# Query weights in two halves by heads, and three weight splits moved into the unit loops of both attentions

## The chip, the cores and the metric

The kernel runs on one core of a Trainium2 chip. The metric is the device time of one execution in microseconds (us), as the median of several runs; lower is better. All times below come from one profiled execution, in us from the start of its span, unless a sentence says otherwise.

## The reference

The program is two transformer layers over a batch of 4 sequences of 256 tokens with 256 features. Layer 0 first mixes a graph into the input: similarities of a 64-wide context, a sigmoid, and a mask that keeps the top 30% of each row. Then come attention (16 heads of 128, 4 key heads, rotary embedding) and a mixture of 8 experts with the top two picked per token. Layer 1 first does a cross attention on the same context, then attention (32 heads of 64, 8 key heads, no rotary embedding) and again 8 experts. Cut to what the change concerns, an attention is:

```
q, k, v = x @ wq, x @ wk, x @ wv        # wq: 256 x 2048, wk and wv: 256 x 512
probs   = softmax(causal(q @ k.T / sqrt(hd)))
out     = (probs @ v) @ wo              # wo: 2048 x 256
```

## The kernel before, in words

Everything lies in one program for the five engines, which are ordered by semaphores alone. The two attentions are built by the same function, `front_phase`, with a `Layer` that holds their sizes.

**Weights.** The products with the attention's weights are made from two parts of each operand, a high part (rounded to the matmul's format) and a low part (what the rounding left), three matmuls for each product (`TERMS`). The four weight matrices lie side by side in a 128-partition tile of 10,240 columns and are handled in five pieces of 2,048 columns (`PIECES`, `PIECE`): piece 0 is the key and value weights, pieces 1 and 2 the query weights, pieces 3 and 4 the output weights. Before the change the query weights are laid out by rows of the contraction: piece 1 has rows 0 to 127 for all 2,048 query columns, piece 2 rows 128 to 255. So each query needs both. `split_high` (L181) lets ScalarE (ACT) copy a piece into its high part and raises `w_hi`; `split_low` (L187) lets GpSimd (POOL) or VectorE (DVE) subtract the high part from the raw piece and raises the piece's own semaphore in `w_lo`.

**Units.** A unit is a pair of heads of one sequence: 8 units for each sequence in layer 0, 16 in layer 1. Each engine runs a hand-written order of its own over the units `u`. For TensorE (PE) step `u` is: `scores(u)`, `queries(u + 2)`, now and then a graph transpose, the transposes of the next sequence (`turn_rows`, L411), keys and value rows of it, then `turn(u - 2)` (transposes of the probabilities, L469), `values(u - 3)` and `output(u - 4)` (the product with the output weights, L507). `project` (L415 to L427) makes keys and queries; before the matmuls it waits for piece 0, and for the first unit of a sequence for pieces 1 and 2 also. `output` waits for pieces 3 and 4 at the first unit of a sequence.

ACT's step: exponentials of unit `u` (L587), now and then normalizing the rows of the next sequence (L559), copies of the turned probabilities (L595) and the high part of unit `u - 3`'s result (L627). DVE's step: the low part of a result (L967), row maxima (L955), the reciprocals of the sums (L963), taking the next queries out of PSUM (L932 to L937). POOL's step: `divide(u - 1)` (L736, the probabilities times the reciprocals), `rope` of the queries of `u + 2` in layer 0 (L743), in steps 1 and 2 a `split_low` of piece 3 and of piece 4, and `coefficients` of the next sequence at step 3 (L713 to L729), which ACT's normalizing waits for.

**Ahead of the loop in layer 0.** DVE picks the top of the first sequence's similarities in ten rounds (L841, L846), applies the threshold (L856, two instructions, each with two inputs in SBUF), mixes the graph into x (L865, L868) and computes the row scales. PE turns the graph between (L402). Meanwhile ACT splits pieces 0 to 2, scales x for the mix (`blend`, L650), splits pieces 3 and 4, and normalizes. POOL subtracts pieces 0 to 2.

**Ahead of the loop in layer 1.** ACT splits pieces 0 to 2, then normalizes the first sequence (L559), makes its features' high part (L571), then splits pieces 3 and 4. DVE subtracts pieces 0 to 2 and then makes the features' low part (L915), on which PE's first keys wait (L426).

```
            for u in range(G + Y_AT + 3):
                if 1 <= u < G + 1:
                    divide(u - 1)
                if u + 2 < G:
                    rope("Q", u + 2)
                if u in (1, 2):
                    split_low(nc, g, nc.gpsimd, lay.n, PIECE_Q + u - 1)
                for c in range(NB):
                    if c and u == lay.due("M", c):
                        coefficients(c)
```

Of the kernel before, what the change touches and what calls it, by code (L numbers as in the profile page):

```python
# [23 lines left out]
P = 128  # L24
# [3 lines left out]
KB = D // P  # L28
# [20 lines left out]
NXS = (NE + 1) * NB * S // P  # L49

QW, KW = 2048, 512
OB = QW // P
WK0, WV0, WO0 = KB * QW, KB * (QW + KW), KB * (QW + 2 * KW)
WA = WO0 + OB * D
PIECE = KB * 2 * KW
# [119 lines left out]
def high_weights(g, first, n):  # L175
    if first >= WO0:
        return g["whi_o"][:, first - WO0:first - WO0 + n]
    return g["whi_qkv"][:, first:first + n]
# [8 lines left out]
def split_low(nc, g, engine, n, p):  # L187
    engine.wait_ge(g["w_hi"], n * len(PIECES) + p + 1)
    at = slice(PIECES[p], PIECES[p] + PIECE)
    engine.tensor_tensor(g["wlo"][:, at], g["wraw"][:, at], high_weights(g, PIECES[p], PIECE).bitcast(F32), ALU.subtract).then_inc(g["w_lo"][p], 1)  # L190


def front_phase(nc, g, sem, scratch, lay):
# [3 lines left out]
    tag, hd, U, KU = f"a{lay.n}", lay.hd, lay.units, lay.kunits  # L197
# [8 lines left out]
    def weights(part, first, n):  # L206
        return high_weights(g, first, n) if part == 0 else g["wlo"][:, first:first + n]
# [109 lines left out]
    w_rd = sem(f"{tag}_w_rd")  # L317
    psQ, psS, psT, psO, psW = [bank[0], bank[7]], bank[1:3], bank[3:5], bank[5], bank[6]
    PIECE_Q, PIECE_O = 3, 5
    CH = 10  # L320

    def ready(*job):
# [4 lines left out]
    with nc.Block() as block:  # L327
# [21 lines left out]
        def _(pe):  # L349
            def enter(*job):  # L350
                if ring.uses(*job):
                    pe.wait_ge(q_free[ring.bank(*job)], ring.uses(*job))
                return psQ[ring.bank(*job)]
# [60 lines left out]
            def project(job, b, columns, first):  # L414
                ps = enter(*job)  # L415
                pe.wait_ge(yb_lo, b + 1)
                pe.wait_ge(q_free[ring.bank("X", b)], ring.uses("X", b) + 1)
                pe.wait_ge(g["w_lo"][0], lay.n + 1)
                if first == 0:
                    for p in range(1, PIECE_Q):  # L420
                        pe.wait_ge(g["w_lo"][p], lay.n + 1)
                for i in range(columns // P):
                    for k in range(KB):
                        at = (WK0 + k * KW if job[0] == "K" else k * QW) + first + i * P
                        for wp, xp in TERMS:
                            mm = nc.tensor.matmul(ps[:, i * S:(i + 1) * S], weights(wp, at, P), yb[b % 2][xp][:, k, :],  # L426
                                                  start=(k == 0 and wp + xp == 0), stop=(k == KB - 1 and wp == 1))  # L427
                mm.then_inc(q_full[ring.bank(*job)], 1)

            def keys(b, n):  # L430
                project(("K", b, n), b, 2 * hd, 2 * n * hd)

            def queries(u):
                project(("Q", u), u // U, 2 * hd, 2 * (u % U) * hd)
# [60 lines left out]
            def output(u):  # L495
                b, at = divmod(u, U)
                pe.wait_ge(o_lo, u + 1)
                if at == 0:
                    if b >= 1:
                        pe.wait_ge(w_rd, b)  # L500
                    for p in range(PIECE_Q, PIECE_O):
                        pe.wait_ge(g["w_lo"][p], lay.n + 1)
                for t in range(TS):
                    for i in range(HB):
                        c = at * HB + i
                        for wp, xp in TERMS:
                            mm = nc.tensor.matmul(psW[:, t * D:(t + 1) * D], oT[u % 3][xp][:, i * S + t * P:i * S + (t + 1) * P],  # L507
                                                  weights(wp, WO0 + c * D, D),
                                                  start=(c == 0 and t == 0 and wp + xp == 0),
                                                  stop=(c == OB - 1 and wp == 1), skip_group_check=True)  # L510
                mm.then_inc(out_mm, 1)
# [9 lines left out]
            for u in range(G + Y_AT + 3):  # L521
# [15 lines left out]
                for c in range(NB):  # L537
                    at = u - (c + 1) * U
# [14 lines left out]
        def _(act):  # L553
            def normalize(b):
                act.wait_ge(chain, CH * (b + 1))
                for t in range(TS):
# [95 lines left out]

            if lay.n == 0:
                graph_start()
                for p in range(PIECE_Q):
                    split_high(nc, g, act, 0, p)
                blend(0)
                for p in range(PIECE_Q, PIECE_O):
                    split_high(nc, g, act, 0, p)
            if lay.n == 1:  # L660
                for p in range(PIECE_Q):
                    split_high(nc, g, act, 1, p)
            normalize(0)
            features(0)
            if lay.n == 1:
                for p in range(PIECE_Q, PIECE_O):
                    split_high(nc, g, act, 1, p)
            for u in range(G + Y_AT + 2):
                if u < G:
# [15 lines left out]
                for c in range(NB):  # L685
                    at = u - (c + 1) * U
# [15 lines left out]
        def _(pool):  # L702
            half = con[:, C_HALF:C_HALF + TS]

            def coefficients(b):
                mean, var = mv[:, b * TS:(b + 1) * TS, 0], mv[:, b * TS:(b + 1) * TS, 1]
                c = [coef[:, i, :] for i in range(10)]
                done = b * CH
                pool.wait_ge(means, TS * (b + 1))
# [61 lines left out]
            if lay.n == 0:  # L771
                pool.wait_ge(con_in, 16)
                nc.gpsimd.memset(zero[:, 0:D], 0.0).then_inc(zeroed, 1)
                nc.gpsimd.tensor_copy(zero[:, D:XW], con[:, C_DUM:C_DUM + 1]).then_inc(zeroed, 1)
                pool.wait_ge(stats, 2 * NT + 1)
                nc.gpsimd.tensor_tensor(gq[:, 1, :], gq[:, 0, :], con[:, C_HALF:C_HALF + NT], ALU.pow).then_inc(rstd, 1)
                for p in range(PIECE_Q):
                    split_low(nc, g, nc.gpsimd, 0, p)
            pool.wait_ge(chain, 4)
            nc.gpsimd.tensor_tensor(coef[:, 10:12, :], coef[:, 0:5:4, :],  # L780
# [4 lines left out]
            for u in range(G + Y_AT + 3):  # L785
                if 1 <= u < G + 1:
                    divide(u - 1)
                if u + 2 < G:
                    rope("Q", u + 2)
                if u in (1, 2):  # L790
                    split_low(nc, g, nc.gpsimd, lay.n, PIECE_Q + u - 1)
                for c in range(NB):
                    if c and u == lay.due("M", c):
                        coefficients(c)
                    for n in range(KU):
                        if u == lay.due("K", c, n):
                            rope("K", c, n)
                for c in range(NB):
                    at = u - (c + 1) * U
                    if at == Y_AT:  # L800
                        mean_squares(c)
                    if at == Y_AT + 2:
                        send(c)

        @block.vector
        def _(dve):
# [255 lines left out]
            if lay.n == 0:  # L1062
                rounds(1, 1, 3)
            if lay.n == 1:
                for p in range(PIECE_Q):
                    split_low(nc, g, nc.vector, 1, p)
            features(0)
            take("K", 0, 0)
# [4 lines left out]
            for u in range(G + Y_AT + 3):  # L1073
                b, at = divmod(u, U)
# [20 lines left out]
                for c in range(NB):  # L1095
                    at = u - (c + 1) * U
# [781 lines left out]
```

## Time and profile before

| | us |
|---|---|
| median of 3 runs | 1278.33 (1277.94 to 1278.52) |
| profiled execution, its own time | 1275.28 |
| span of the profiled execution | 1273.5 |
| PE busy | 1090.3 (86%) |
| DVE busy | 704.4 (55%) |
| ACT busy | 626.2 (49%) |
| POOL busy | 409.8 (32%) |

The span reaches from the first to the last instruction; the profiled execution's own time has 1.8 us more around it. Busy times are sums over the whole span, and the stages in it have different limits, so what the change is worth has to be read in the stages that it touches: 0 to about 110 us (layer 0's attention, start) and about 645 to 705 us (layer 1's). In a line of the timeline, the bracket at the end is how long the engine had been idle and whose result ended that.

### The profile page before, as it was taken

To read this page: it belongs to the slowest core of one execution; us is meant where nothing else is said; L and a number is where in the kernel's file an instruction comes from. 1 tells how busy PE (TensorE), PEld (TensorE's weight loads), DVE (VectorE), ACT (ScalarE), POOL (GpSimd) and SP (SyncE) were. 2 spreads that over 40 slices of the span, in tenths; PEclk is the share of its full clock that TensorE was granted. 3 is DMA by queue.
4 is the path that set the end of the run, shared out by engine and by line. 5 is a ranking of instruction groups with operands and counts; after the bars stand their busy time and mean duration, and the time that the engine had idled before them with its cause. 6 is when DMAs were issued, how large, how long until landed. Compare 5 with 4: busy or idle time off the path is not lost. (4 is left out here: it accounts for less than half of the span.)

```text
span 1273.5 us, 21717 instructions
## 1 busy us (share of the span) xinstructions
PE 1090.3 (86%) x6440; PEld 755.2 (59%) x6440; DVE 704.4 (55%) x2497; ACT 626.2 (49%) x1797; POOL 409.8 (32%) x599
## 2 busy tenths in 40 slices
PE   3569889898399991888958999999995899999994
PEld 2458778796266560333336777777774566666652
DVE  5899988673224544798755547455553123332333
ACT  6235545554244331787956677676773332222221
POOL 3274555543200232443207344344443100000132
PEclk9989999999699995698979999999998899999997
DMA  9970000004281218000000000000014524040013
GB/s 321 291 212 2 1 18 1 18 17 199 62 312 54 102 64 315 4 1 1 1 1 1 2 2 19 1 5 14 2 43 190 169 126 197 2 191 9 17 46 133
DMA packets 38640, 100.77 MB, mean 79 GB/s; under 512 B 3008, under 2 KB 31488, under 8 KB 35840
## 3 DMA queue, kind: packets, MB, share of 16 engines
q1 hardware_dynamic: 34784, 89.13, 20.0%
q0 software_dynamic: 3744, 10.24, 2.3%
q8 instruction: 58, 0.95, 0.3%
q14 instruction: 54, 0.44, 0.1%
HBM read 67.03 MB, written 32.33 MB: 78 GB/s over the span
## 5 line engine op out<-in xcount | busy, mean ns | idle before, releaser
L1245 PE MATMUL bank<-ring,e_xsT 128*128 x552 | 263.1, 599 | 0.8 <-ACT e_xsT L1286 0.4
L587 ACT ACTIVATE a_p<-a_p,a_nmax 128x128 f32<-128x128 f32 (+1 forms) x384 | 170.1, 444 | 168.3 <-DVE a_nmax L955 168.0
L736 POOL TENSOR_TENSOR a_p<-a_p,a_rinv 128x256 f32<-128x256 f32 x192 | 154.9, 828 | 241.7 <-DVE a_rinv L963 241.3
L1319 DVE TENSOR_TENSOR e_hid<-e_up,bank 128x256 f32<-128x256 f32 x138 | 58.1, 421 | 238.5 <-ACT e_up L1293 180.0
L1293 ACT ACTIVATE e_up<-bank 128x256 f32<-128x256 f32 x138 | 53.0, 384 | 267.5 <-PE bank L1245 267.4
L1219 POOL DMA_INDIRECT ys<-rows,e_home x46 | 44.2, 961 | 362.0 <-DVE rows L1328 361.1
L1245 PEld LDWEIGHTS bank<-ring,e_xsT 128*128 128x128 f32 x552 | 105.0, 192 | 77.1 <-issue 70.4
L955 DVE CUSTOM_DVE_ANT_0 a_p<-bank,con 128x128 f32<-128x128 f32 (+1 forms) x384 | 115.8, 353 | 47.9 <-issue 47.5
L426 PE MATMUL bank<-a_yb,whi_qkv 128*128 128x256 f32 x640 | 134.7, 307 | 8.3 <-DVE a_yb L915 4.6
L1264 PE MATMUL bank<-ring,e_hidT 128*128 x552 | 141.8, 380 | 0.0
L426 PEld LDWEIGHTS bank<-a_yb,whi_qkv 128*128 128x128 f32 x640 | 102.9, 195 | 33.0 <-issue 23.3
L967 DVE TENSOR_TENSOR a_oT<-bank,a_oT 128x256 fp32r<-128x256 f32 (+1 forms) x96 | 49.1, 512 | 120.5 <-ACT a_oT L627 120.1
L460 PE MATMUL bank<-a_kT,a_qT 64*128 64x256 f32 (+3 forms) x768 | 107.9, 345 | 3.0 <-POOL a_qT L743 1.9
L507 PE MATMUL bank<-whi_o,a_oT 128*128 128x256 f32 x512 | 108.8, 308 | 0.0
L1264 PEld LDWEIGHTS bank<-ring,e_hidT 128*128 128x128 f32 x552 | 94.2, 190 | 7.2
L595 ACT ACTIVATE a_pT<-bank 128x384 f32<-128x384 f32 x192 | 82.0, 476 | 29.6 <-PE bank L469 29.1
L426 PE MATMUL bank<-a_yb,wlo 128*128 128x256 f32 x320 | 91.7, 287 | 0.0
L1539 DVE TENSOR_REDUCE x_nmax<-bank 128x2 f32<-128x512 f32 x128 | 81.4, 683 | 17.3 <-PE bank L1684 15.4
L507 PEld LDWEIGHTS bank<-whi_o,a_oT 128*128 128x128 f32 x512 | 81.2, 191 | 13.1 <-issue 11.0
L469 PE MATMUL bank<-con,a_p 128*128 128x128 f32 x576 | 81.5, 279 | 8.3 <-POOL a_p L736 7.6
L460 PEld LDWEIGHTS bank<-a_kT,a_qT 64*128 64x128 f32 (+1 forms) x768 | 70.9, 189 | 15.2 <-issue 3.7
L1625 ACT ACTIVATE x_pT<-bank 128x512 f32<-128x512 f32 x128 | 70.8, 605 | 17.1 <-PE bank L1696 16.8
(209 smaller groups left out, 1934.5 us busy)
## 6 DMA issues: line engine op xcount, KB each, us to landing
ring<-wm SPq DMA_DIRECT2D x6, 6144.0 KB, 18.2
xs<-g_zero SPq DMA_DIRECT2D x2, 9252.0 KB, 62.1
wraw<-wa SPq DMA_DIRECT2D x10, 1024.0 KB, 12.7
rows<-xs SPq DMA_DIRECT2D x46, 128.5 KB, 2.1
k_rep<-ctx_rep SPq DMA_DIRECT2D x4, 1024.0 KB, 5.1
keys<-k_part SPq DMA_DIRECT2D x4, 512.0 KB, 2.6
x_keys<-keys SPq DMA_DIRECT2D x4, 512.0 KB, 6.3
x_planes<-ys SPq DMA_DIRECT2D x8, 256.0 KB, 7.6
```

The source lines that it names most:

```text
L426: mm = nc.tensor.matmul(ps[:, i * S:(i + 1) * S], weights(wp, at, P), yb[b % 2][xp][:, k, :], start=(k == 0 and wp + xp == 0), stop=(k == ...
L460: mm = nc.tensor.matmul(psS[i][:, c0:c0 + n], lhs, rhs, start=True, stop=True)
L469: mm = nc.tensor.transpose(psT[i][:, j * P:(j + 1) * P], pr[u % 3][:, i, j * P:(j + 1) * P], ident)
L507: mm = nc.tensor.matmul(psW[:, t * D:(t + 1) * D], oT[u % 3][xp][:, i * S + t * P:i * S + (t + 1) * P], weights(wp, WO0 + c * D, D), start ...
L587: nc.scalar.activation(p, p, ACT.Exp, scale=-1.0, bias=nmax[u % 3][:, k:k + 1], accum_out=total[u % 3][:, k:k + 1]).then_inc(expd, 1)
L595: nc.scalar.activation(prT[u % 2][:, i, :], psT[i][:, 0:W], ACT.Copy).then_inc(t_sb, 1)
L736: nc.gpsimd.tensor_tensor(p, p, r[:, :, k:k + 1].to_broadcast([P, 2, n]), ALU.mult).then_inc(p_ok, 1)
L955: nc.vector.tensor_tensor_reduce(pr[u % 3][:, i, c0:c0 + n], psS[i][:, c0:c0 + n], con[:, m:m + n], -lay.scale, 3.0e38, ALU.add, ALU.min, ...
L1245: mm = nc.tensor.matmul(psH[s % 2][:], xsT[:, t, k, :], ring[:, bass.ds(w, 2 * CF)], start=(k == 0), stop=(k == KB - 1))
L1264: mm = nc.tensor.matmul(psD[s % 2][:, 0:D], hidT[s % 2][:, k, :], ring[:, bass.ds(w, D)], start=(k == 0), stop=(k == FB - 1))
L1539: nc.vector.tensor_reduce(nmax[u % 2][:, t].rearrange("p (h e) -> p h e", e=2)[:, :, e], psS[e][:].rearrange("p (h s) -> p h s", h=2), AX_ ...
L1625: nc.scalar.activation(pT[u % 4][:, q // 2, q % 2], psP[q % 2][:], ACT.Exp, scale=float(1.0 / np.sqrt(np.float32(XD)))).then_inc(expd, 1)
```

## The change

It lays the query weights out in two halves by heads, so that piece 1 holds everything that the first half of a sequence's units needs and piece 2 what the second half needs. Each use then waits for its own piece alone: keys for piece 0, a query for piece 1 or 2, an output for piece 3 or 4 according to its half. Piece 2 is no longer split ahead of the loops. ACT splits its high part after `blend(0)` in layer 0 and after `features(0)` in layer 1. POOL subtracts it within the loop, and the two output pieces move too: in layer 0 pieces 2, 3, 4 at steps 0, 2, 4; in layer 1 piece 3 at step 1, piece 2 at step 3, piece 4 at step 5. The number of instructions and of bytes stays; one of layer 1's three DVE subtractions becomes a POOL subtraction.

```diff
+QH = QW // 2
...
+    LOW_AT = ({0: 2, 2: 3, 4: 4}, {1: 3, 3: 2, 5: 4})[lay.n]
...
-                pe.wait_ge(g["w_lo"][0], lay.n + 1)
-                if first == 0:
-                    for p in range(1, PIECE_Q):
-                        pe.wait_ge(g["w_lo"][p], lay.n + 1)
+                half, at_half = divmod(first, QH)
+                pe.wait_ge(g["w_lo"][0 if job[0] == "K" else 1 + half], lay.n + 1)
...
-                        at = (WK0 + k * KW if job[0] == "K" else k * QW) + first + i * P
+                        at = (WK0 + k * KW + first if job[0] == "K" else (half * KB + k) * QH + at_half) + i * P
...
-                    for p in range(PIECE_Q, PIECE_O):
-                        pe.wait_ge(g["w_lo"][p], lay.n + 1)
+                if at % (U // 2) == 0:
+                    pe.wait_ge(g["w_lo"][PIECE_Q + at // (U // 2)], lay.n + 1)
...
             if lay.n == 0:
                 graph_start()
-                for p in range(PIECE_Q):
+                for p in range(2):
                     split_high(nc, g, act, 0, p)
                 blend(0)
-                for p in range(PIECE_Q, PIECE_O):
+                for p in range(2, PIECE_O):
                     split_high(nc, g, act, 0, p)
             if lay.n == 1:
-                for p in range(PIECE_Q):
+                for p in range(2):
                     split_high(nc, g, act, 1, p)
             normalize(0)
             features(0)
             if lay.n == 1:
-                for p in range(PIECE_Q, PIECE_O):
+                for p in range(2, PIECE_O):
                     split_high(nc, g, act, 1, p)
...
-                for p in range(PIECE_Q):
+                for p in range(2):
                     split_low(nc, g, nc.gpsimd, 0, p)
...
-                if u in (1, 2):
-                    split_low(nc, g, nc.gpsimd, lay.n, PIECE_Q + u - 1)
+                if u in LOW_AT:
+                    split_low(nc, g, nc.gpsimd, lay.n, LOW_AT[u])
...
             if lay.n == 1:
-                for p in range(PIECE_Q):
+                for p in range(2):
                     split_low(nc, g, nc.vector, 1, p)
```

The function that lays the weights out in memory (`attention`, on the host, ahead of the run) puts the two halves of `wq` side by side.

## Rows read from the trace of the kernel before

**Rows 1.** Windows: us, each engine's busy us (instructions), PE clock, DMA share, GB/s.
```profile
0.00:46.00 46.00, 12.78 (x28) 7.82 (x28) 30.70 (x116) 22.99 (x29) 16.81 (x11) 1.00 0.99 313
692.00:730.00 38.00, 37.88 (x303) 29.95 (x303) 23.63 (x122) 25.89 (x94) 13.20 (x18) 1.00 0.01 2
```

**Rows 2.** Line L190: duration ns min/median/max, first and last start us.
```profile
L190 POOL TENSOR_TENSOR wlo<-wraw,whi_o x4: 4504/4579/4582, 69.7 to 676.8; 128x2048 fp32r<-128x2048 f32 x4
L190 POOL TENSOR_TENSOR wlo<-wraw,whi_qkv x3: 4485/4530/4537, 21.6 to 30.6; 128x2048 fp32r<-128x2048 f32 x3
L190 DVE TENSOR_TENSOR wlo<-wraw,whi_qkv x3: 2283/2284/2286, 650.0 to 654.4; 128x2048 fp32r<-128x2048 f32 x3
```

**Rows 3.** Line L856 in 25 to 40 us and in 70 to 90 us.
```profile
L856 DVE SCALAR_TENSOR_TENSOR g_left<-g_sim,g_top,g_sig x2: 474/2297/4120, 31.2 to 35.3; 128x256 f32<-128x256 f32 x2
...
L856 DVE SCALAR_TENSOR_TENSOR g_left<-g_sim,g_top,g_sig x2: 1478/2956/4434, 77.4 to 81.7; 128x256 f32<-128x256 f32 x2
```

**Rows 4.** Timeline, POOL, layer 0: start us, us, instruction, [idle before, releaser].
```profile
21.56 13.49 POOL L190 TENSOR_TENSOR wlo<-wraw,whi_qkv 128x2048 fp32r<-128x2048 f32 x3 [7.53 <-ACT whi_qkv L184]
...
62.19 1.29 POOL L743 TENSOR_TENSOR a_qT<-a_qT,a_rot 128x512 f32<-128x512 f32 x1 [4.89 <-DVE a_rot L934]
...
77.03 4.50 POOL L190 TENSOR_TENSOR wlo<-wraw,whi_o 128x2048 fp32r<-128x2048 f32 x1
81.48 1.45 POOL L743 TENSOR_TENSOR a_kT<-a_kT,a_rot 128x512 f32<-128x512 f32 x1
...
96.32 1.28 POOL L743 TENSOR_TENSOR a_qT<-a_qT,a_rot 128x512 f32<-128x512 f32 x1
```

**Rows 5.** Timeline, PE and one DVE row, layer 0.
```profile
68.33 0.51 PE L426 MATMUL bank<-a_yb,whi_qkv 128*128 128x256 f32 x2 [1.03 <-DVE a_rot L934]
...
71.31 0.81 PE L469 MATMUL bank<-con,a_p 128*128 128x128 f32 x6
...
106.61 0.82 PE L469 MATMUL bank<-con,a_p 128*128 128x128 f32 x6
...
74.50 0.68 DVE L934 TENSOR_TENSOR a_rot<-bank,con 64x512 f32<-64x512 f32 x1
```

**Rows 6.** Timeline, ACT, DVE and PE, start of layer 1's attention.
```profile
647.32 5.51 ACT L184 ACTIVATE whi_qkv<-wraw 128x2048 fp32r<-128x2048 f32 x3 [2.80 <-PEq L1424]
...
655.01 0.84 ACT L571 ACTIVATE a_yb<-bank,sm 128x256 fp32r<-128x256 f32 x2 [0.22 <-PE bank L411]
...
656.57 0.87 DVE L915 SCALAR_TENSOR_TENSOR a_yb<-bank,sm,a_yb 128x256 fp32r<-128x256 f32 x2
...
657.54 0.77 PE L426 MATMUL bank<-a_yb,whi_qkv 128*128 128x256 f32 x2 [2.57 <-DVE a_yb L915]
```

**Rows 7.** Timeline, POOL, layer 1.
```profile
676.84 4.58 POOL L190 TENSOR_TENSOR wlo<-wraw,whi_o 128x2048 fp32r<-128x2048 f32 x1
681.37 1.62 POOL L736 TENSOR_TENSOR a_p<-a_p,a_rinv 128x256 f32<-128x256 f32 x2
683.08 0.24 POOL L713 TENSOR_SCALAR a_coef<-mv 128x2 f32<-128x2 f32 x1
...
696.00 1.62 POOL L736 TENSOR_TENSOR a_p<-a_p,a_rinv 128x256 f32<-128x256 f32 x2 [2.71 <-DVE a_rinv L963]
```

**Rows 8.** Timeline, PE, layer 1.
```profile
683.04 0.87 PE L469 MATMUL bank<-con,a_p 128*128 128x128 f32 x6 [1.93 <-POOL a_p L736]
...
688.06 0.63 PE L411 MATMUL bank<-con,a_xr 128*128 128x128 f32 x4 [0.67 <-ACT a_xr L559]
...
698.97 0.82 PE L469 MATMUL bank<-con,a_p 128*128 128x128 f32 x6
```

**Rows 9.** Windows around PE's longest idle gap in layer 0's loop after 100 us.
```profile
156.80:160.50 3.70, 0.05 (x1) 0.00 (x0) 3.60 (x15) 3.20 (x14) 1.61 (x2) 0.91 0.00 0
160.50:163.50 3.00, 2.98 (x12) 2.61 (x13) 3.00 (x12) 0.98 (x2) 2.17 (x3) 0.54 0.00 0
```

**Rows 10.** Timeline, PE, the longest idle gap in layer 1's loop.
```profile
841.47 0.66 PE L360 MATMUL bank<-con,y 128*128 128x128 f32 x4 [2.34 <-DVE a_qT L937]
```

More of the change, by code:

```diff
@@ L1842, in attention @@
     def attention(n):
-        return np.concatenate([blocks(inputs[f"L{n}_ffn_{k}"]) for k in ("wq", "wk", "wv", "wo")], axis=1)
+        w = [inputs[f"L{n}_ffn_{k}"] for k in ("wq", "wk", "wv", "wo")]
+        return np.concatenate([blocks(w[0][:, :QH]), blocks(w[0][:, QH:])] + [blocks(m) for m in w[1:]], axis=1)
     def experts(n):
```

## The prediction, made before the changed kernel ran

> **What bounds the kernel now.** I looked first at the windows of the two stretches that the change touches. Up to 46 us PE is busy for only 12.78 us and DVE for 30.70; everything there waits for DVE's picking of the graph. From 692 to 730 us PE is busy for 37.88 of 38.00 [rows 1]. So ahead of the loops a microsecond counts where it lies on DVE's chain, and within a loop where PE has to wait for it. Then I read the splits by their line: POOL needs 4.5 to 4.6 us for one, DVE 2.28 [rows 2]. Then the lines that run beside them. The threshold L856 takes 474 ns, but the first of its pair at 31.2 took 4120 [rows 3]: it starts within POOL's third split (three in 13.49 from 21.56, so until 35.05) and its second starts at 35.3, just after it [rows 4]. At 77.4 the same happens: 4434 ns beside a split that ends at 81.53, then 1478 beside POOL's rope of a key, which ends at 82.93 [rows 3, 4]. The reader is to see that DVE does not share here; it stands until POOL is through. Last, the timelines of PE and POOL, for what the splits in the loops hold up.
>
> **The change, part by part.**
>
> Layer 0, ahead of the loop. The third POOL split goes away, so POOL is through at 21.56 + 2 x 4.50 = 30.56 [rows 4], before L856 starts at 31.2. Both of its instructions then take 474: the gain is 4.12 - 0.47 = 3.65 us [rows 3]. It lies on DVE's chain, and nothing late steps into its place: POOL and ACT have only instructions left there that wait for DVE. The bounds are 0 (L856 waited for something else) and 3.65; I take 3.65, since ends match in both places.
>
> ACT's high part of piece 2 comes after blend(0), still ahead of 30 us; no one needs it before 62 us. Free. No DMA is moved, and PE's waits stay as many; each is on one semaphore that is long raised, but for those named below.
>
> Layer 0, step 0. A split now follows the rope of 62.19, so from 63.48 to 68.06 in the old times [rows 2, 4]. Behind it on POOL wait divide(0) and the rope of unit 3. Divide(0) would end at about 68.06 + 1.6 = 69.7; PE turns those probabilities at 71.31 [rows 5]. The rope ends at 71.0, and unit 3's scores come after 71.31 + 0.81 = 72.1. The waiting instruction on PE is new: the queries of unit 4 need piece 2, and they start at 68.33, having waited for DVE [rows 5], 0.27 after the split. Free by a little; at worst 0.3, if the split is as long as its longest and the hand-over takes a tenth or two.
>
> Layer 0, steps 1 and 2. Step 1 loses its split, step 2 keeps one. DVE hands over unit 4's queries at 75.18 [rows 5]; POOL, no longer late with divide(1), can rope them until 76.6 rather than 77.03, so this split, the key's rope and with them L856 end 0.4 earlier [rows 4]. PE waits for L856 there, so I count -0.4. It may also come out as -1.4: if L856's second instruction gets in ahead of the key's rope, it takes 474 and not 1478 [rows 3].
>
> By the Trainium skill, "SBUF — State Buffer", section "Who interferes with whom", a VectorE instruction with two SBUF inputs and a GpSimd instruction that reads SBUF exclude each other, and whichever issues first holds out the other for its whole length. That speaks against the change, since a split put into a loop can stop DVE for 4.5 us there; by it, too, only the order decides about the 1.0 us above. The trace agrees on the length of the stop (4120 ns until 35.3).
>
> The instructions of the kind that stops are L856 and L868; neither falls into steps 0 and 4. DVE's others in these steps take one operand from PSUM.
>
> Layer 0, step 4. The split follows the rope of 96.32, so it runs to about 102.2; divide(4) then ends near 103.8, and PE turns unit 4 at 106.61 [rows 4, 5]. Free, with 2.8 to spare.
>
> Layer 1, ahead of the loop. DVE's third split, which starts at 654.4 [rows 2], is gone, so its features can start there and not at 656.57 [rows 6]: 2.2 us. The other input, ACT's features, ends at 655.85 now and comes 5.51 / 3 = 1.84 earlier, at 654.0, as ACT also has one split fewer ahead of it [rows 6]. So DVE decides, and PE's first keys come at 655.4 instead of 657.54 [rows 6]. -2.2. ACT's moved split ends by about 659.5, before the first exponentials.
>
> Layer 1, steps 1 to 4. POOL's work in this order was: split, divide(1), split, divide(2), coefficients. Now it is split, divide(1), divide(2), split, coefficients. The coefficients still start after the same sum of work, in old times at 683.05 instead of 683.08 [rows 7]. PE's 1.93 us wait at 683.04 goes away, but ACT's normalizing still comes with the coefficients, so PE gets its transposes at 688.06 as before [rows 8] and waits there 0.7 + 1.9 = 2.6 to 2.9 us instead. Nothing gained, nothing lost.
>
> Layer 1, step 5. A new split runs behind divide(4), which ends at 693.3, so until 697.9. Divide(5), which started at 696.00, starts then [rows 7] and ends at 699.5. PE wants it at 698.97 [rows 8], in the stretch where PE is never idle [rows 1]: +0.6. Bounds 0 (PE already late by as much) and 0.6.
>
> **The sum:** -3.65 - 0.4 - 2.2 + 0.6 = -5.65 us. The profiled execution would come to 1269.6 (span 1267.9). It lies 3.05 below the median of the runs shown; the same difference off the median gives 1278.33 - 5.65 = 1272.7.
>
> **The rivals.**
>
> *Everything as above, but PE's clock falls in layer 1.* PE's two waits of step 4 and 5 become one of up to 2.9 us. After an idle gap of 3.7 us the granted clock was 0.54 over the next 3.00 us [rows 9], that is mostly at 1.2 GHz instead of 2.4, which costs 3.00 x 0.46 = 1.4 us of work; after a gap of 2.34 us four transposes took 0.66 [rows 10], next to 0.63 at 688.06 [rows 8], so it had not fallen. 2.9 lies between, nearer to the gap without a fall. If it falls, PE is late by 1.4, but the 0.6 at step 5 is then hidden: 0.8 worse, 1273.5.
>
> The Trainium skill, "TensorE: Matmul & The Clock Gate", section "Part 1: The HAM clock gate", says that the slow clock is the default and recent activity releases it. By it merging two short gaps into a longer one is a risk of its own. The rows bear out both sides of it.
>
> *The prologue's 3.65 doesn't come.* L856 would be held by something else that ends near 35 us, or POOL's second split would end after 31.2 (the margin is 0.65). Against it speak the same ends at 81.7 and the 474 of the second instruction. What is left is -0.4 - 2.2 + 0.6 = -2.0: 1276.3.
>
> *Slower: each split in a loop is paid in full.* Each loop has three of them now instead of two. If PE stood at divide's result in layer 0 as it did for 1.93 us in layer 1 [rows 8], both further splits would cost their length: 2 x 4.58 - 3.65 - 2.2 = +3.3, 1281.6. It decides from the point at which POOL's delay is longer than the 1.6 and 2.8 us between the end of divide and PE's turning at 71.31 and 106.61. For it speaks that POOL's order is strict; against it that POOL sat idle for 4.89 and 2.71 before instructions of these stretches [rows 4, 7].
>
> *That the change does nothing at all* (each use still waiting for every piece) I exclude: keys wait for piece 0 alone, and the piece that moved is not needed until the second half of a sequence's units.
>
> **How the numbers follow.** The forecast gets 0.72, the clock 0.10, the lost prologue 0.13, the paid splits 0.05. The first two are faster by over 0.2% (2.6 us, about what a measurement of this kernel can tell from no change): 0.82. The third is within 0.2%: 0.13. The last is slower: 0.05. Low end: the sum without the 0.6, with the 1.0 of L856's second instruction and 0.4 for the spread of the runs: 1278.33 - 3.65 - 0.4 - 2.2 - 1.0 - 0.4 = 1270.7. High end: the lost prologue, with a little spread, 1276.5.
>
> **What would show it.** Right: L856's pair at 31.2 takes under 1 us; PE's first keys of layer 1 start near 657.54 - 3.65 - 0.4 - 2.2 = 651.3; the wait at divide(2) in layer 1 is gone and the one at L411 has grown to nearly 3 us; PE waits about 0.6 for POOL at unit 5. Wrong: L856 still takes 4 us; PE waits for `w_lo` at unit 4 of layer 0, or for POOL in more places than now; the granted clock in the 3 us after L411 in layer 1 is below 1.

## The result, and the profile after

The changed kernel took **1269.34 us** (median of 4 runs, 1268.73 to 1273.40) where the kernel before took 1278.42 beside it (4 runs, 1277.94 to 1280.05): a ratio of 0.9939 [0.9922, 0.9956], 9.1 us less by the medians. The forecast was 1272.7 with a range of 1270.7 to 1276.5. The sign was right; the time lies 1.4 below the range.

The profiled execution of after took 1273.40, the longest of its four, and only 1.88 less than the profiled one of before (1275.28). So two numbers ask for an explanation: 9.1 by the medians is more than the 5.65 of the sum, and 1.9 by the profiles is less.

The page of the kernel after, its span and busy times:

```profile
span 1271.6 us, 21703 instructions
...
PE 1094.5 (86%) x6440; PEld 758.3 (60%) x6440; DVE 698.2 (55%) x2496; ACT 626.2 (49%) x1797; POOL 413.7 (33%) x600
```

PE has 4.2 us more busy time than before for the same matmuls (a second execution of the kernel before has 1095.7, so this need not come from the change). Where the granted clock is lower, the same matmuls take longer; below, six transposes take 0.82 or 1.51.

**Layer 0, ahead of the loop.** The threshold's line in the kernel after, 25 to 40 us and then 70 to 90 us (duration ns min/median/max, first and last start):

```profile
L856 DVE SCALAR_TENSOR_TENSOR g_left<-g_sim,g_top,g_sig x2: 466/472/477, 31.2 to 31.6; 128x256 f32<-128x256 f32 x2
...
L856 DVE SCALAR_TENSOR_TENSOR g_left<-g_sim,g_top,g_sig x2: 1479/2727/3975, 74.1 to 78.0; 128x256 f32<-128x256 f32 x2
```

At 31.2 the pair takes 466 and 477 where [rows 3] had 4120 and 474. Within the loop the first still takes 3975: it stands beside a split there as before. The timeline of POOL after, layer 0, says which one:

```profile
21.52 9.02 POOL L191 TENSOR_TENSOR wlo<-wraw,whi_qkv 128x2048 fp32r<-128x2048 f32 x2 [6.83 <-ACT whi_qkv L185]
36.87 1.01 POOL L780 TENSOR_TENSOR a_coef<-a_coef,con 128x4 f32<-128x4 f32 x1 [6.33 <-DVE a_coef L900]
...
60.17 4.57 POOL L191 TENSOR_TENSOR wlo<-wraw,whi_qkv 128x2048 fp32r<-128x2048 f32 x1
64.70 1.61 POOL L736 TENSOR_TENSOR a_p<-a_p,a_rinv 128x256 f32<-128x256 f32 x2
...
73.32 4.49 POOL L191 TENSOR_TENSOR wlo<-wraw,whi_o 128x2048 fp32r<-128x2048 f32 x1
77.77 1.44 POOL L743 TENSOR_TENSOR a_kT<-a_kT,a_rot 128x512 f32<-128x512 f32 x1
...
93.86 4.58 POOL L191 TENSOR_TENSOR wlo<-wraw,whi_o 128x2048 fp32r<-128x2048 f32 x1
98.38 1.62 POOL L736 TENSOR_TENSOR a_p<-a_p,a_rinv 128x256 f32<-128x256 f32 x2
```

Two splits in 9.02 instead of three in 13.49 [rows 4]; POOL is through at 30.54. The split of step 2 covers 73.32 to 77.81, and the key's rope gets in at 77.77 ahead of L856's second instruction, which again takes 1479. PE in the same stretch, first one row of the kernel before, then the kernel after:

```profile
46.47 0.77 PE L426 MATMUL bank<-a_yb,whi_qkv 128*128 128x256 f32 x2 [1.99 <-DVE a_yb L915]
```

```profile
42.81 0.77 PE L426 MATMUL bank<-a_yb,whi_qkv 128*128 128x256 f32 x2 [2.04 <-DVE a_yb L915]
...
65.07 0.50 PE L426 MATMUL bank<-a_yb,whi_qkv 128*128 128x256 f32 x2 [1.03 <-DVE a_rot L934]
...
79.64 1.09 PE L404 MATMUL bank<-con,g_left 128*128 128x128 f32 x4 [5.96 <-DVE g_left L856]
```

The first keys start at 42.81; before it was 46.47, so 3.66 came. The queries of unit 4 (65.07) wait for DVE, 1.03 as in [rows 5], not for piece 2: the split of step 0 ended at 64.74. At the second graph transposes (L404, L402 before) PE waits 5.96. The row of the kernel before (the first three of its four transposes):

```profile
83.36 0.87 PE L402 MATMUL bank<-con,g_left 128*128 128x128 f32 x3 [6.43 <-DVE g_left L856]
```

6.43 against 5.96: the 0.4 came too. No row of PE in steps 0 and 4 waits for POOL.

Yet not all of this is left at the end of step 4. There PE waits for DVE ahead of the values of unit 1. The row in the kernel before, in the kernel after, and in a second execution of the kernel after (run "again" below):

```profile
93.08 1.10 PE L482 MATMUL bank<-a_pT,a_v 128*128 128x512 f32 x2 [1.40 <-DVE a_oT L967]
...
89.37 2.04 PE L482 MATMUL bank<-a_pT,a_v 128*128 128x512 f32 x2 [2.42 <-DVE a_oT L967]
...
89.36 1.10 PE L482 MATMUL bank<-a_pT,a_v 128*128 128x512 f32 x2 [0.96 <-DVE a_oT L967]
```

Both executions of the kernel after go on 3.7 earlier than the kernel before. In the first, PE had waited 2.42, and the granted clock is 0.59 over the next 4.00 us; in the other two rows it is 1.00. At unit 3 the first is 2.15 ahead of the kernel before, the second 3.75. Of all profiles below (those with filler matmuls aside) five have this order of splits in layer 0 (three of the changed kernel, and below "layer 0 alone" and the splits moved in layer 1): three of them lose 1.6 here and two nothing. The four with three splits ahead of layer 0's loop lose nothing here.

**Layer 1.** ACT, DVE and PE at the start, kernel after:

```profile
646.84 3.71 ACT L185 ACTIVATE whi_qkv<-wraw 128x2048 fp32r<-128x2048 f32 x2 [2.79 <-PEq L1424]
...
652.74 0.84 ACT L571 ACTIVATE a_yb<-bank,sm 128x256 fp32r<-128x256 f32 x2 [0.22 <-PE bank L413]
...
651.68 2.28 DVE L191 TENSOR_TENSOR wlo<-wraw,whi_qkv 128x2048 fp32r<-128x2048 f32 x1
653.89 0.87 DVE L915 SCALAR_TENSOR_TENSOR a_yb<-bank,sm,a_yb 128x256 fp32r<-128x256 f32 x2
654.85 0.77 PE L426 MATMUL bank<-a_yb,whi_qkv 128*128 128x256 f32 x2 [2.15 <-DVE a_yb L915]
```

DVE goes from its second split straight into the features, and PE's keys follow at 654.85: 2.69 earlier than in [rows 6]. ACT had started its splits 0.48 earlier (646.84 for 647.32), so 2.21 of it is the split that went away. Then POOL in layer 1, kernel after:

```profile
668.20 4.57 POOL L191 TENSOR_TENSOR wlo<-wraw,whi_o 128x2048 fp32r<-128x2048 f32 x1
672.74 3.17 POOL L736 TENSOR_TENSOR a_p<-a_p,a_rinv 128x256 f32<-128x256 f32 x4
675.88 4.56 POOL L191 TENSOR_TENSOR wlo<-wraw,whi_qkv 128x2048 fp32r<-128x2048 f32 x1
680.52 0.24 POOL L713 TENSOR_SCALAR a_coef<-mv 128x2 f32<-128x2 f32 x1
...
690.67 4.58 POOL L191 TENSOR_TENSOR wlo<-wraw,whi_o 128x2048 fp32r<-128x2048 f32 x1
695.19 1.63 POOL L736 TENSOR_TENSOR a_p<-a_p,a_rinv 128x256 f32<-128x256 f32 x2
```

This is the order that the prediction wrote down: split, two divides, split, coefficients, and at step 5 a split ahead of divide(5). And PE, kernel after, first its timeline, then two windows (us, busy us of PE, PEld, DVE, ACT, POOL, PE clock, DMA share, GB/s):

```profile
674.40 0.87 PE L469 MATMUL bank<-con,a_p 128*128 128x128 f32 x6 [1.23 <-POOL a_p L736]
...
685.49 0.63 PE L413 MATMUL bank<-con,a_xr 128*128 128x128 f32 x4 [2.79 <-ACT a_xr L559]
...
686.85 1.51 PE L469 MATMUL bank<-con,a_p 128*128 128x128 f32 x6 [0.72 <-ACT a_pT L595]
...
697.29 0.82 PE L469 MATMUL bank<-con,a_p 128*128 128x128 f32 x6
```

```profile
682.85:686.85 4.00, 0.64 (x5) 0.46 (x5) 0.00 (x0) 2.60 (x6) 2.78 (x6) 0.96 0.00 0
686.85:690.85 4.00, 4.00 (x22) 2.84 (x22) 2.13 (x14) 3.29 (x13) 1.75 (x3) 0.61 0.00 0
```

The two waits of [rows 8] have become one of 2.79, as forecast (2.6 to 2.9). What the forecast did not take as likeliest stands in the second window: after this gap, and 0.72 more for ACT behind it, the granted clock is 0.61 over 4.00 us, mostly its lower level, and six transposes take 1.51 where [rows 8] has 0.82 for six of them. So PE is late by more than POOL's new delay: at 697.29 the transposes of step 5 start with no wait at all, though divide(5) ran only from 695.19.

### The profile page after: what moved, and what is told of

The parts are those of the page before. It is cut to its first block and busy times, and to the rows that moved or that the text cites. A ratio compares the mean times of both kernels' runs of the same rounds, so it can differ in the third digit from the quotient of the medians.

```text
span 1271.6 us, 21703 instructions
## 1 busy us (share of the span) xinstructions
PE 1094.5 (86%) x6440; PEld 758.3 (60%) x6440; DVE 698.2 (55%) x2496; ACT 626.2 (49%) x1797; POOL 413.7 (33%) x600
## 5 line engine op out<-in xcount | busy, mean ns | idle before, releaser
L426 PE MATMUL bank<-a_yb,whi_qkv 128*128 128x256 f32 x640 | 135.6, 308 | 6.8 <-DVE a_yb L915 4.2
L426 PEld LDWEIGHTS bank<-a_yb,whi_qkv 128*128 128x128 f32 x640 | 103.8, 196 | 31.2 <-issue 23.3
L426 PE MATMUL bank<-a_yb,wlo 128*128 128x256 f32 x320 | 92.0, 288 | 0.0
L469 PE MATMUL bank<-con,a_p 128*128 128x128 f32 x576 | 82.0, 280 | 6.4 <-POOL a_p L736 5.7
```

The costliest lines, as they stand in the source:

```text
L469: mm = nc.tensor.transpose(psT[i][:, j * P:(j + 1) * P], pr[u % 3][:, i, j * P:(j + 1) * P], ident)
```

## The experiments

Two theories were set against each other. **A**: the prediction's sum is about right, and a single execution strays from it by several us, so that four of them give a median of 1269.3 or 1272.7 as it falls. **B**: the change really gives 7 or more us, through a part of it that the prediction priced too low; then one layer alone shows the surplus.

**The same kernel again.** No edit.

> The changed kernel once more, unaltered. Theory A (the local terms are as forecast, -5.65 us in sum, and the rest of the -9.1 is where PE's clock happens to fall and rise after its idle gaps, which differs from execution to execution): the ratio comes out nearer 0.9956 than 0.993, and the profile loses and gains in other places than the first profile of the same kernel did (that one lost 1.5 us between unit 10 and unit 12 of layer 0). Theory B (the change is worth more than I summed, some 3 us in a place I did not price): the ratio stays at 0.993 or below.

Six runs: median 1271.23 (1268.97 to 1274.53), ratio 0.995 [0.9937, 0.9964], nearer to A's 0.9956 than to B's 0.993. The two intervals overlap. Neither theory is ruled out, but 1269.34 is no longer the number to explain.

**One part undone: the third split ahead of layer 0's loop again.**

```diff
-    LOW_AT = ({0: 2, 2: 3, 4: 4}, {1: 3, 3: 2, 5: 4})[lay.n]
+    LOW_AT = ({2: 3, 4: 4}, {1: 3, 3: 2, 5: 4})[lay.n]
```

with three pieces instead of two ahead of the loop in ACT's and POOL's lists of layer 0.

> Layer 0's piece 2 is split ahead of the loop again, as before the change, and step 0 has no split; all else as changed. Theory A: L856 at 31.2 is held until POOL's third split ends (4.1 us instead of 0.5), so PE's first keys come 3.65 later than in the changed kernel, and the time is 3.6 above it. Rival (something else held L856): it takes 0.5 all the same, and the time is that of the changed kernel.

The line of the threshold (25 to 40 us) and then PE's first keys, with this kernel:

```profile
L856 DVE SCALAR_TENSOR_TENSOR g_left<-g_sim,g_top,g_sig x2: 472/2296/4119, 31.3 to 35.3; 128x256 f32<-128x256 f32 x2
```

```profile
46.58 0.76 PE L426 MATMUL bank<-a_yb,whi_qkv 128*128 128x256 f32 x2 [2.04 <-DVE a_yb L915]
```

4119 is back, and the keys are at 46.58 for 42.81. The mechanism of this term and its size are shown at its place: one split of POOL costs DVE 3.65 us there. In the whole time it is less clear: median 1272.67 (1272.34 to 1275.47, 6 runs), ratio 0.996 [0.9947, 0.9973], only 1 to 2 above the changed kernel where 3.6 was expected. Beside all sixteen runs of the changed kernel (below) the means differ by 1.5 [-0.1, 3.0], so 3.6 is outside: the term is shown at its place, not in the time. The loss of 1.6 in step 4 of layer 0, which this profile does not have and three of the five with the earlier start do, may be part of the difference; that is argued, not shown.

**Each layer's part alone.** Layer 1 as before (its three splits ahead of the loop, pieces 3 and 4 at steps 1 and 2), and layer 0 as before in the same way:

```diff
-    LOW_AT = ({0: 2, 2: 3, 4: 4}, {1: 3, 3: 2, 5: 4})[lay.n]
+    LOW_AT = ({0: 2, 2: 3, 4: 4}, {1: 3, 2: 4})[lay.n]        # layer 0's part alone
+    LOW_AT = ({1: 3, 2: 4}, {1: 3, 3: 2, 5: 4})[lay.n]        # layer 1's part alone
```

> The query weights in halves, the later splits in layer 0's attention alone; layer 1 splits its pieces as before. Theory A: 3.65 + 0.4 = 4.05 faster than before the change (ratio 0.9968). Theory B: the rest that I did not price lies here, if this part alone is faster by 6 or more.

> The query weights in halves, the later splits in layer 1's attention alone; layer 0 splits its pieces as before. Theory A: 2.2 earlier at PE's first keys of layer 1, of which 0.6 (or with a fall of PE's clock up to 1.4) are given back by unit 6, so 0.8 to 1.6 faster (ratio 0.9987 to 0.9994). Theory B: 3 or more faster.

Layer 0's part alone gave 1272.64 (10 runs), ratio 0.9963 [0.995, 0.9976]; layer 1's alone 1275.59 (12 runs), 0.9975 [0.9963, 0.9987]. Beside 1278.5 that is 4.7 [3.1, 6.4] and 3.2 [1.7, 4.7]. B's 6 in layer 0 is at the edge of its interval and A's 4.1 inside it. In layer 1 A's at most 1.6 is just outside and B's at least 3 inside, so this part speaks for B. The parts don't settle it by their times.

**The kernel before, a second profile.** No edit of before.

> The kernel before once more, for a second profile. Theory A (PE's clock rises and falls at other moments in each execution): up to the first keys of layer 0 it agrees with the first profile within 0.3 us, and later its units lie up to 2 us off it, in steps, each beside a stretch with another granted clock. Theory B (the spread of the runs comes from elsewhere): the offset grows without such stretches.

This one shows where executions part. One row of PE, at the same place in the first profile of the kernel before, and the window that begins there:

```profile
764.62 0.66 PE L360 MATMUL bank<-con,y 128*128 128x128 f32 x4 [2.22 <-DVE a_qT L937]
```

```profile
764.60:768.60 4.00, 3.98 (x33) 3.04 (x34) 1.36 (x5) 3.26 (x11) 2.24 (x4) 1.00 0.02 4
```

And in the second profile of the kernel before:

```profile
768.10 0.84 PE L360 MATMUL bank<-con,y 128*128 128x128 f32 x4 [2.22 <-DVE a_qT L937]
```

```profile
768.00:772.00 4.00, 3.90 (x20) 2.88 (x21) 0.92 (x3) 2.69 (x9) 2.31 (x4) 0.57 0.02 4
```

The same kernel, the same gap of 2.22 us behind the same DVE instruction; once the clock stays at 1.00, once it is 0.57 over the next 4 us and PE gets 20 matmuls through instead of 33. That alone costs 1.6 us here: the second profile is late by 3.5 at this row and by 5.1 from there to the end of the attention.

The same can be read all along the two layers. This table gives the start of a row of PE minus the start of the same row in the first profile of before, in us (keys: L426; units: L469's transposes of that unit):

| profile | first keys, layer 0 | unit 28, layer 0 | first keys, layer 1 | unit 60, layer 1 | its own time |
|---|---|---|---|---|---|
| before, second | +0.24 | +0.83 | +2.73 | +5.10 | 1280.74 |
| changed, first | -3.66 | -0.35 | -2.69 | -1.63 | 1273.40 |
| changed, again | -3.40 | -3.09 | -5.22 | -5.91 | 1268.97 |
| changed, third | -3.27 | +0.15 | +0.12 | +1.79 | 1277.18 |
| third split undone | +0.11 | +0.22 | -1.82 | -2.56 | 1272.48 |
| layer 0 alone | -3.65 | -1.87 | -1.54 | -1.67 | 1273.79 |
| layer 1 alone | +0.14 | +0.10 | -0.42 | +0.80 | 1275.62 |

At the first keys of layer 0 every execution lies where the splits put it, to a few tenths: -3.3 to -3.7 where the third split is gone, about 0.1 to 0.2 where it isn't. Later the second profile of before is up to 5.1 off the first, where A had expected up to 2. By unit 28 the three profiles of one and the same changed kernel are 3.2 us apart, at unit 60 7.7, and their times differ by 8.2. From unit 28 to the first keys of layer 1 only the split of DVE, -2.2, belongs to the change; two of the three move by -2.1 and -2.3 there, the third by 0.0, and for that no row is shown here. The start of layer 1's loop has the pattern once more. Windows from the first keys on, kernel after, and the same kernel again:

```profile
654.85:658.85 4.00, 3.46 (x14) 3.17 (x15) 2.11 (x5) 4.00 (x3) 0.00 (x0) 0.50 0.00 0
658.85:662.85 4.00, 4.00 (x21) 3.12 (x20) 1.63 (x11) 1.08 (x6) 0.00 (x0) 0.53 0.00 0
```

```profile
652.32:656.32 4.00, 3.46 (x16) 3.16 (x17) 2.12 (x5) 4.00 (x3) 0.00 (x0) 0.62 0.00 0
656.32:660.32 4.00, 4.00 (x30) 2.99 (x30) 1.96 (x12) 2.36 (x10) 0.00 (x0) 1.00 0.00 0
```

Same wait (2.15 for DVE), same work. In the first the clock stays at its lower level for over 7 us, in the second it rises within 4, and in the second window 21 matmuls go through in the one and 30 in the other.

**The changed kernel a third time.** No edit.

> The changed kernel a third time, for the size alone: ten runs so far have a mean 7.5 us below that of the runs of before, with 2.0 between single runs. Theory A (local terms, 5.25 in sum): the mean of these runs is near 1273. Theory B (2 us more): it is near 1271, and the profile shows where, if its offsets at the first keys and at unit 6 of both layers are larger than -3.65 and -1.2.

Median 1272.13 (1269.93 to 1277.18, 6 runs), mean 1272.70: nearer to A's 1273, but with a standard error of 1.2 B's 1271 is not excluded. The mean granted clock of each run goes with its time: of the sixteen runs of the three sets, the ten at 0.938 and above took 1270.3 in the mean, the six at 0.936 and below 1273.9. (It is only a mean over the whole span; the first profile has 0.938 and took 1273.40.) Together the sixteen have a mean of 1271.6 and a median of 1270.6, and a standard deviation of 2.5; sixty runs of the kernel before have a mean of 1278.4 and a standard deviation of 1.6 (1275.3 to 1281.7). The difference of the means is **6.8 [5.5, 8.1]**. The forecast's 5.65 is in it, the first set's 9.1 is not; but B's 7 is in it too, so this alone does not decide.

**The clock's share, taken out.** If idle gaps and the clock after them make the spread, short matmuls of no use put into PE's gaps should take some of it away from both kernels. The same fillers in the kernel before and in the changed one, ahead of and behind the transposes of the first sequence and ahead of the second graph transposes:

```diff
+            def fill(n):
+                for _ in range(n):
+                    nc.tensor.matmul(psW[:, 0:S], ident, con[:, C_COS:C_COS + S], start=True, stop=True)
...
+            fill(8 if lay.n == 0 else 5)
             turn_rows(0)
+            fill(3)
...
+                        if c == 1:
+                            fill(10)
```

> The kernel before, with matmuls on constants into a PSUM bank that is not yet in use, put into PE's idle stretches ahead of both attentions' loops (8 and 5 ahead of the first row transposes, 3 behind them) and 10 ahead of the second graph transposes. They add no result. If PE's clock is what the starts of the attentions pay for, the first units run at the full clock: 2 us less at the start of layer 0, up to 4 at that of layer 1, 1 to 2 behind the second L402: 4 to 7 us faster than before. If it is not, the time stays or rises by what the fillers delay.

> The changed kernel with the same fillers, beside the one before. Theory A (the part of the gain above the sum of the local terms is the clock's rise and fall at the starts, which the fillers take away from both): the difference to the kernel before with fillers is that of the local terms as the profiles showed them, -3.65 - 0.45 - 2.2 + 1.0, so 5 to 5.5 us. Theory B (some 2 us of real gain in another place): 7 to 7.5 us.

The kernel before with fillers: 1277.26 (11 runs), ratio 0.9988 [0.9977, 1.0]; the changed one: 1272.24 (1271.16 to 1273.20, 5 runs), ratio 0.9948 [0.9934, 0.9962]. The fillers alone, expected to give the kernel before 4 to 7 us, gave about 1, and its interval reaches nothing: the 2.6 us won by unit 2 of layer 0 were lost again at unit 3. There a further gap, which they don't cover (1.40 without them), is followed by the lower clock, 0.57 over 4.00 us (PE, kernel before with fillers):

```profile
91.86 1.99 PE L486 MATMUL bank<-a_pT,a_v 128*128 128x512 f32 x2 [2.81 <-DVE a_oT L975]
```

The changed kernel's runs with fillers lie within 2.0 us of each other, but those of the kernel before with fillers over 6.6 (1274.05 to 1280.65): the fillers did not take the spread away from both. Nor did they make the changed kernel faster (a mean of 1272.2 for 1271.6 without). Between the two kernels with fillers the change is worth 5.4 in the means (1277.56 - 1272.18, [3.9, 6.9] by twice the standard error), 5.0 in the medians, and 7.4 between the two profiled executions. A had 5 to 5.5, in the middle of the interval; B had 7 to 7.5, just outside. This speaks for A and does not settle it.

**Better places for the splits.** If the account above is right, two places leave time lying. In layer 1 the wait of 2.79 and the clock's fall after it come from splits that POOL has ahead of the coefficients. In layer 0 the split of step 2 stands beside L856 and the key's rope.

```diff
-                if u in LOW_AT:
-                    split_low(nc, g, nc.gpsimd, lay.n, LOW_AT[u])
+                for p in LOW_AT.get(u, ()):
+                    split_low(nc, g, nc.gpsimd, lay.n, p)
...
+    LOW_AT = ({0: (2,), 2: (3,), 4: (4,)}, {0: (2, 3), 8: (4,)})[lay.n]          # layer 1 only
+    LOW_AT = ({0: (2,), 1: (3,), 4: (4,)}, {1: (3,), 3: (2,), 5: (4,)})[lay.n]   # layer 0 only
+    LOW_AT = ({0: (2,), 1: (3,), 4: (4,)}, {0: (2, 3), 8: (4,)})[lay.n]          # both
```

> As changed, but layer 1's pieces 2 and 3 are split on POOL in step 0, before its first divide, and piece 4 in step 8. Theory (POOL's splits ahead of divide and coefficients set PE's waits at units 1 to 6): PE's wait of 1.2 for POOL at unit 1 and of 2.8 at L411 go, and with the latter the fall of the clock that follows it (about 1): 4 to 5 us faster than the changed kernel, near 1266. Rival (those waits lie beside another one, ACT's or DVE's): 1 us faster or nothing.

> As changed, but layer 0's piece 3 is split in step 1 instead of step 2, so that it no longer runs beside the threshold L856. Theory (L856 is held for as long as POOL's instruction lasts): L856's pair at 73.7 takes 1 to 2.5 us instead of 5.4, PE's wait at L404 falls from 6.0 to 2 to 3, and the time is 3 to 4 below the changed kernel, near 1267. Rival (something else holds DVE there): no change.

> Both of these together. If the two waits are independent, the gains add: 7 to 9 us faster than the changed kernel, near 1263. If PE's clock gives part of it back, 4 to 6.

| splits moved in | median (range, runs) | ratio to before |
|---|---|---|
| layer 1 | 1268.30 (1267.21 to 1268.65, 4) | 0.9925 [0.9909, 0.9942] |
| layer 0 | 1270.42 (1265.67 to 1272.88, 6) | 0.9935 [0.9912, 0.9958] |
| both | 1264.56 (1261.15 to 1268.43, 4) | 0.9889 [0.9869, 0.9909] |

Against the mean of the sixteen runs of the changed kernel (1271.6) the means are lower by 3.5 [2.1, 4.9] in layer 1, 1.6 [-1.0, 4.2] in layer 0 and 7.0 [3.7, 10.2] in both. The first two fall short of the 4 to 5 and 3 to 4 that were expected, though the intervals reach them; the third is at the low end of its 7 to 9.

POOL and then PE, layer 1, with the splits moved in layer 1:

```profile
655.53 4.56 POOL L191 TENSOR_TENSOR wlo<-wraw,whi_qkv 128x2048 fp32r<-128x2048 f32 x1 [6.42 <-ACT whi_qkv L185]
660.04 4.57 POOL L191 TENSOR_TENSOR wlo<-wraw,whi_o 128x2048 fp32r<-128x2048 f32 x1
...
698.40 4.57 POOL L191 TENSOR_TENSOR wlo<-wraw,whi_o 128x2048 fp32r<-128x2048 f32 x1
```

```profile
673.65 0.82 PE L469 MATMUL bank<-con,a_p 128*128 128x128 f32 x6
...
681.73 0.60 PE L413 MATMUL bank<-con,a_xr 128*128 128x128 f32 x4
682.51 0.84 PE L469 MATMUL bank<-con,a_p 128*128 128x128 f32 x6 [0.18 <-ACT a_pT L595]
```

Both splits run in time that POOL had stood idle. The rows at 673.65 and 681.73 have no bracket: the waits of 1.23 and 2.79 that stood there are gone, the clock does not fall (0.84 for six transposes, not 1.51), and from unit 0 to unit 3 PE gains 5.0 us on its place (-1.90 to -6.91 against the first profile of before). Nearly all of it is idle time: PE stands for 0.18 between these units here, for 4.74 in the changed kernel and for 4.56 in the kernel before. At unit 6 it still has the 5.0 (-6.93). The six profiles with the changed kernel's order in layer 1 (three of the changed kernel, the undone third split, layer 1 alone, the split moved in layer 0) lose 0.9 to 1.0 us between units 3 and 6 instead, and the changed kernel with fillers 1.8.

In layer 0 the moved split is gone from L856's side. The threshold (70 to 90 us) and PE behind it, splits moved in layer 0:

```profile
L856 DVE SCALAR_TENSOR_TENSOR g_left<-g_sim,g_top,g_sig x2: 1026/1251/1476, 74.2 to 75.2; 128x256 f32<-128x256 f32 x2
```

```profile
76.77 1.08 PE L404 MATMUL bank<-con,g_left 128*128 128x128 f32 x4 [3.01 <-DVE g_left L856]
```

1026 for 3975, a wait of 3.01 for 5.96, and 2.87 gained at unit 1. Between units 2 and 3 this profile loses 2.6 with the clock (-7.56 to -4.95), as the first profile of the changed kernel does (-4.74 to -2.15), so beside that one it keeps 2.8. The runs show little of the gain: they spread over 7.2.

With the fillers (five instead of ten at the graph) on top of both:

> Both moved steps, with the fillers (5 instead of 10 ahead of the second graph transposes). The gains of the steps (about 6.5) and of the fillers should add as far as they don't mend the same fall of the clock: 4 to 6 us faster than the moved steps alone, near 1260.

It came to **1259.57** (1257.31 to 1260.90, 5 runs), ratio 0.9853 [0.9839, 0.9866]: the best version of this study. PE at the second graph transposes and at layer 1's first keys:

```profile
74.99 0.63 PE L404 MATMUL bank<-con,g_left 128*128 128x128 f32 x4 [0.84 <-DVE g_left L864]
...
647.33 0.48 PE L430 MATMUL bank<-a_yb,whi_qkv 128*128 128x256 f32 x2 [1.32 <-DVE a_yb L923]
```

The gaps before these rows are short and the matmuls take what they take at the higher clock: four transposes 0.63 for 1.09, two key matmuls 0.48 for 0.77. The first keys of layer 1 are 7.5 earlier than in the first profile of the changed kernel. Fillers that were worth about 1 to the kernel before and nothing to the changed one are worth some 5 here (1264.56 to 1259.57; in the means 5.3 [2.1, 8.5]), of 4 to 6 expected.

## Why the prediction was wrong, and where it was right

Point by point, in the order of its sum:

- **L856 held by the third split, -3.65: right at its place.** 4120 became 466, the keys came 3.66 earlier, and the split put back brought 4119 and 46.58. In the time, putting it back cost 1.5 [-0.1, 3.0].
- **Steps 0 and 4 of layer 0 free: right.** PE's queries of unit 4 wait for DVE as before. The margin was 0.33 at 65.07. (DVE's others there do not all take an operand from PSUM, as the prediction says: MAX8 and MATCH_REPLACE8 read SBUF alone. Beside the split of step 0 they kept their times, 0.74 for two and 0.41.)
- **Steps 1 and 2, -0.4: right** (5.96 for 6.43), and the rope did win over L856's second instruction, so the -1.4 of the bound did not come.
- **These 4.1 us of layer 0 last to the end: not so.** The sum put PE's clock in layer 0 at nothing. The prediction's sign, first keys of layer 1 near 651.3, failed: they came at 654.85. ACT's splits there, ahead of which only layer 0's gain can show, started 0.48 earlier and not 4.1. At unit 28 of layer 0 the four profiles in the table with both of these terms stand at -0.35, -3.09, +0.15 and -1.87. Three of them lost 1.6 in step 4, with the lower clock behind PE's wait for DVE, and two of these another 1.5 to 1.6 between units 10 and 12, where every profile has a gap of some 3.6 us and the lower clock behind it, for a longer or shorter time.
- **DVE's third split of layer 1, -2.2: right** (2.21), as was the claim that DVE decides and not ACT.
- **Layer 1, steps 1 to 4, nothing: the wait is right (2.79 of 2.6 to 2.9), what follows it is not.** The step "2.9 lies between, nearer to the gap without a fall" failed. The clock fell after this gap in seven profiles of seven. The mechanism of the rival that had 0.10 came true, its time of 1273.5 did not.
- **Step 5, +0.6: mis-sized.** PE never waits for POOL there, since it is late from the clock; between units 3 and 6 it loses 0.9 to 1.0 through the clock instead. The rival had this mechanism, the one hiding the other, with 1.4 for it.

The terms as measured come to -3.66 - 0.46 - 2.21 + 1.0 = -5.3, where the forecast had -5.65; the pair of kernels with fillers gives 5.0 to 5.4, [3.9, 6.9]. So the sum was a fair account of the work that the change touches, at its places. What it left out, the clock's falls in step 4 of layer 0 and in layer 1, makes the time longer; the result was shorter than the range, so that is not what put it outside.

**The step that failed is the low end's "0.4 for the spread of the runs".** Three runs of the kernel before stood on record then and happened to lie within 0.58; but the profiled execution lay 3.05 below their median, and the prediction says so without widening its range. Sixty runs of that kernel spread over 6.4, sixteen of the changed one over 8.5, with a standard deviation of 2.5 for the latter. By an estimate from this 2.5, a median of four such runs strays by 1 to 2 us without any cause in the change; the first four gave 1269.34, the next sets 1271.23 and 1272.13. That the first set lay below the range was in part the luck of four runs: the mean of all sixteen, 1271.6, lies in it, their median, 1270.6, at its edge. What makes two executions differ is shown at two places: after one and the same idle gap the clock falls in one execution and not in another (0.57 and 1.00 after 2.22 us), and after a wait it rises early or late (1.00 and 0.53). A second profile of the same kernel, or the granted clock over the 4 us behind every gap of 2 to 3 us, would have shown this; I read it behind two gaps only, and took the longer one's fall and the shorter one's lack of it for a rule.

What stays open: the pooled difference of 6.8 [5.5, 8.1] lies 1.5 above the -5.3 of the measured terms, just beyond its interval, and layer 1 alone gave 3.2 [1.7, 4.7] where its terms give 1.2. The loss in step 4 of layer 0 makes this surplus larger, not smaller. It may be that the new order makes a fall of the clock elsewhere less frequent; no run here shows that, and the single profiles, 8 us apart, can't.

## What to carry to other kernels

Before you give a range, run the kernel before several times and look at two profiles of it: where executions part by several us, no sum of terms can hold a median of four more closely than that. A split that is moved into a loop is free where the engine stood idle and costs its neighbours where a DVE instruction like L856, with two SBUF inputs, runs beside it (3975 ns for 466) or a chain of coefficients is queued behind it; so place it by the idle stretches of POOL's timeline, not by even steps. And a wait on PE costs more than its length if the clock falls behind it: in layer 1, taking PE's waits away gave their length up to unit 3 (4.74 less 0.18 of idle time, 5.0 in all) and by unit 6 also kept the 0.9 to 1.0 that the clock takes in the changed kernel. A time won ahead of a loop can be lost in it in the same way, as in step 4 of layer 0.

## What was not expected

The same gap of 2.22 us left the granted clock at 1.00 in one execution and at 0.57 in another of the same kernel; a gap of 2.79 (2.77 in one) was followed by the lower level in all seven profiles that have it: the six transposes behind it took 1.17 to 1.51 for 0.82. But a gap of 2.81 (L486) left it at 1.00 over 4.00 us in the fastest kernel with fillers (at 84.74), and at 0.57 in the kernel before with fillers (at 91.86). Useless matmuls in PE's gaps gave the kernel before about 1 us of the 4 to 7 expected, as another gap (2.81) took the gain back, and nothing to the changed one, but 5 to the kernel whose own waits had been taken away first: here the effect of closing one gap depended on the gaps that were left.
